# A fused two-layer gated block: another place for the expert products, the transposed expert table and the last selects

**Trace summary.** The page is one execution under the profiler, slowest core; times in us unless marked ns, Lnnn a source line. Parts: engine busy times, 40 slices in busy tenths (PEclk is TensorE's granted clock), DMA queues, the critical chain, the costliest instruction groups (busy, mean ns, idle before and its releaser), DMA issues.

```text
span 79.1 us, 1992 instructions; the slowest of 8 cores (77.8 to 79.1 us)
## 1 busy us (share of the span) xinstructions
PE 68.8 (87%) x551; PEld 55.8 (71%) x551; DVE 59.4 (75%) x278; ACT 46.6 (59%) x85; POOL 32.0 (40%) x45
## 2 busy tenths in 40 slices
PE   1999899997698988989595788999999999999970
PEld 1988679785597976568464463566677979999960
DVE  1463368888848887672989979997899899979640
ACT  0705447699388515635659998895999989000000
POOL 4515600060000003200088999999949924700000
DMA  0778998992000000000000000000000000001001
GB/s 0 208 189 152 248 184 235 340 288 74 16 4 0 8 0 0 0 0 4 0 0 8 0 0 4 4 0 0 0 0 8 0 0 0 0 0 37 0 0 33
DMA packets 5408, 4.05 MB, mean 51 GB/s; under 512 B 277, under 2 KB 5014, under 8 KB 5398
## 3 DMA queue, kind: packets, MB, share of 16 engines
q1 hardware_dynamic: 5110, 3.80, 18.8%
q10 hardware_dynamic: 288, 0.13, 0.6%
HBM read 3.80 MB, written 0.13 MB: 50 GB/s over the span
## 4 chain that ended last, share of the span: by engine, by line
PE 46%; DMA 16%; DVE 8%; issue 8%; SPq 7%; ACT 5%; POOL 4%; DVEq 0%; ACTq 0%; POOLq 0%
DMA down_in<-in_L_ffn_expert_down 16%; PE summed L701 9%; PE work L701 9%; PE ring L685 5%; PE ring L688 4%; PE ring L715 2%; PE summed L715 2%; PE work L730 2%; DVE top L1319 2%; DVE hh L1235 2%; PE ring L641 1%; SPq L295 1%; SPq L285 1%; POOL cand L362 1%; PE work L688 1%
## 5 line engine op out<-in xcount | busy, mean ns | idle before, releaser
L378 POOL TENSOR_TENSOR weight<-sim 128x1024 f32<-128x1024 f32 x6 | 11.3, 1912 | 0.0
L799 ACT ACTIVATE weight<-ring 128x1024 f32<-128x1024 f32 x8 | 8.0, 1018 | 1.4 <-PE ring L688 1.2
L1383 DVE SCALAR_TENSOR_TENSOR weight<-ring,theta,weight 128x1024 f32<-128x1024 f32 x6 | 7.6, 1280 | 1.0 <-ACT weight L799 0.9
L701 PEld LDWEIGHTS summed<-ident,weight 128*128 128x128 f32 x64 | 7.3, 141 | 1.4 <-issue 0.5
L394 POOL TENSOR_TENSOR weight<-weight,mask 128x1024 f32<-128x1024 f32 x3 | 7.2, 2406 | 2.6 <-ACT mask L1005 2.6
L701 PE MATMUL summed<-ident,weight 128*128 128x128 f32 x64 | 8.0, 273 | 0.1
L701 PE MATMUL work<-ident,weight 128*128 128x128 f32 x64 | 7.3, 272 | 0.0
L701 PEld LDWEIGHTS work<-ident,weight 128*128 128x128 f32 x64 | 7.1, 141 | 0.0
L421 PE MATMUL summed<-warm_in 128*128 128x128 bf16 x51 | 5.5, 284 | 1.6 <-DVE warm_in L1052 1.6
L329 POOL TENSOR_TENSOR rstd<-var_eps,mhalf 128x1 f32<-128x1 f32 x2 | 1.2, 602 | 14.0 <-DVE var_eps L1100 14.0
L1383 DVE SCALAR_TENSOR_TENSOR weight<-weight,theta 128x512 f32<-128x512 f32 (+1 forms) x7 | 6.5, 971 | 0.0
(11 more groups left out here) (235 smaller groups left out, 176.1 us busy)
## 6 DMA issues: line engine op xcount, KB each, us to landing
wq_in<-in_L_ffn_wq SPq DMA_DIRECT2D x2, 512.0 KB, 9.8
down_in<-in_L_ffn_expert_down SPq DMA_DIRECT2D x1, 512.0 KB, 12.7
up<-in_L_ffn_expert_up SPq DMA_DIRECT2D x1, 512.0 KB, 13.0
ffn_in<-in_L_ffn_w_gate SPq DMA_DIRECT2D x1, 256.0 KB, 5.2
ffn_in<-in_L_ffn_w_up SPq DMA_DIRECT2D x1, 256.0 KB, 6.9
ffn_in<-in_L_ffn_w_down SPq DMA_DIRECT2D x1, 256.0 KB, 6.7
keys_in<-in_L_ffn_keys SPq DMA_DIRECT2D x1, 256.0 KB, 7.0
xin<-in_x SPq DMA_DIRECT2D x1, 128.0 KB, 3.2
```

What stands on the lines that cost most here:

```text
L378: tt(weight[:, u, :].rearrange("p (i j) -> p i j", j=NK), half[:, 0, :].unsqueeze(2).broadcast_to([P, NK, NK]), half[:, 1, :].unsqueeze(1) ...
L701: last = mm(sums[t][:, c, :], weight[:, u, c * P:(c + 1) * P], ident[:], start=(at == 0 and c % 4 == 0), stop=(at == HEADS - 1 and c % 4 = ...
L799: cp = lambda o, i: nc.scalar.activation(o, i, ACT.Copy)
L1383: stt(w[:, cols], source[:, cols], theta[:, t, h:h + 1], w[:, cols], ALU.is_ge, ALU.mult).then_inc(selected, 1)
```

**Starting point.**

| what | before |
|---|---|
| time, median of 3 runs | 80.35 us (80.13 to 80.50) |
| profiled execution, its own time | 80.82 us |
| its span on core 4, the slowest | 79.1 us (cores 77.8 to 79.1) |
| granted TensorE clock, all cores | 1.00 of full speed |
| busy: TensorE / VectorE / ScalarE / GpSimd | 68.8 / 59.4 / 46.6 / 32.0 us |
| busy 65 to 70 us: TensorE / VectorE | 5.00 / 5.00 us |
| a ScalarE table load (4 in all) | 1.28 us |
| a PSUM copy of one unit by ScalarE | 1.02 us |
| a select of one unit by VectorE | 1.28 us |
| landing of the expert_down table, from its issue | 12.7 us |

**Computes.**

```python
x_norm = x * rsqrt(mean(x * x) + EPS) * norm_w
q = (x_norm @ wq).reshape(B, T, HEADS, 2, DIM_KEY)              # 8 heads, two half keys
sim = einsum('bthpd,hkpd->pbthk', q, keys)                      # 32 scores for each half
# top 16 of the 32 x 32 sums s1[i] + s2[j] of each head; the experts are the 1024 pairs
hidden = gelu(einsum('btd,bthkd->bthk', x_norm, expert_down[final_idx]), approximate=False)
out = einsum('bthk,bthkd->btd', hidden * relu(final_scores), expert_up[final_idx])
x = x + tanh(g_ffn[1]) * out
```

**Modification.**

- The two transposes of expert_down (`turn_down`) and their ScalarE copies go from around the gate and up products to behind the folding of the keys; 12 fillers stand where one transpose group and 5 fillers were, and 18 fillers further on go.
- The last normalisation is done tile by tile, tile 0's ahead of GpSimd's candidates. The expert products are made tile by tile (128 columns each, all eight chunks into `summed`) in four halves among the scores of tile 1, and Gelu takes one tile in one instruction of 128x1024. The Gelu table is loaded ahead of the low split of tile 0.
- Other PSUM slots for units 2 to 7; the split of tile 1 is transposed after unit 7's products and copied after its copy, so ScalarE's copies of tile 0 stand ahead of that copy and of the masks.
- Tile 1's selects run 10, 11, 14, 15, 9, then halves of 12 and 13; the first two quarters of `weigh(1)` and half of its output product go ahead of the last half of unit 13.

```diff
-LAST_HALVES = ((13, 0), (9, 0), (13, 1), (9, 1))
-SELECTS = tuple((u, 0) for u in (2, 3, 4, 5, 6, 7, 14, 10, 11, 15, 12)) + LAST_HALVES
-SUM_ORDER = ((2, 3, 4, 5, 6, 7, 0, 1), (14, 10, 11, 15, 8, 12, 13, 9))
+LAST_HALVES = ((12, 0), (13, 0), (12, 1), (13, 1))
+SELECTS = tuple((u, 0) for u in (2, 3, 4, 5, 6, 7, 10, 11, 14, 15, 9)) + LAST_HALVES
+SUM_ORDER = ((2, 3, 4, 5, 6, 7, 0, 1), (10, 11, 14, 15, 8, 9, 12, 13))
...
-        slots = {u: (work[:], ring[1][:], ring[0][:])[i % 3] for i, u in enumerate(range(2, 8))}
-        slots.update({12: ring[1][:], 13: ring[0][:], 14: ring[1][:], 15: ring[0][:]})
+        slots = {2: work[:], 3: ring[0][:], 4: work[:], 5: ring[1][:], 6: ring[0][:], 7: work[:],
+                 12: ring[0][:], 13: ring[1][:], 14: ring[0][:], 15: ring[1][:]}
...
+            rstd_of_tile(1, 0)
+            normalise(0)
             candidates(0)
-            rstd_of(3)
-            normalise()
+            rstd_of_tile(1, 1)
+            normalise(1)
...
             pe.wait_ge(wqT_ready, 1)
-            turn_down(0)
             pe.wait_ge(keysT_ready, 1)
-            keep_warm(5, bank[1][:, 0:P])
+            keep_warm(12, bank[1][:, 0:P])
             pe.wait_ge(hqT_ready, 1)
             pe.wait_ge(w_mean_ready, 2)
             gate_and_up(0)
             pe.wait_ge(wqT_ready, 2)
             gate_and_up(1)
-
-            turn_down(1)
             fold_keys(0)
             fold_keys(1)
             turn_ternary(bank[1], 2)
             fold_keys(2)
-            keep_warm(18, spare_fold)
+            turn_down(0)
+            turn_down(1)
...
-            def hidden_units(n):
-                if n == 0:
-                    pe.wait_ge(xnT_ready, 1)
-                for k in range(2):
-                    c = 2 * n + k
-                    last = mm(unit_banks[n][:, k * SEQ:(k + 1) * SEQ], downT[:, c * P:(c + 1) * P], xnT[:], ...
+            def hidden_units(t, j):
+                pe.wait_ge(xnT_ready, t + 1)
+                if t == 1:
+                    pe.wait_ge(hidden_ready, 1)
+                for c in range(j * EC // 2, (j + 1) * EC // 2):
+                    last = mm(summed[:, c, :], downT[:, c * P:(c + 1) * P], xnT[:, t * P:(t + 1) * P], ...
...
             turn_xs(1, 1)
+            turn_xn(0)
             less(0, sim_hm[:, 0, :, 1, :], mid_ready, low_mm)
-            keep_warm(5, spare_value)
+            keep_warm(4, spare_sum)
             pe.wait_ge(xsT_ready, T + 2)
             mm(second_sim, xsT[:, 1, P:2 * P], w_sim[:], start=True, stop=True).then_inc(sim_mm, 1)
+            hidden_units(0, 0)
             turn_split(0)
-            keep_warm(14, spare_value)
+            hidden_units(0, 1)
             less(1, sim_hm[:, 1, :, 0, :], sim_hi_ready, rest_mm)
-            turn_xn()
             pe.wait_ge(pick_const, 3)
             pe.wait_ge(up_in, 16)
-            keep_warm(6, ring[0][:, 0:P])
+            turn_xn(1)
             pairs(2)
+            pairs(3)
+            hidden_units(1, 0)
             less(1, sim_hm[:, 1, :, 1, :], mid_ready, low_mm)
-            hidden_units(0)
-            turn_split(1)
-            pairs(3)
-            pe.wait_ge(splitT_ready, 2)
+            hidden_units(1, 1)
+            pe.wait_ge(selected, chosen(2))
             pairs(4)
...
             pairs(14)
-            hidden_units(2)
-            hidden_units(3)
             sum_head(6)
...
+            project_out(0, 0)
+            project_out(0, 1)
+            sum_head(9)
             for u, part in LAST_HALVES:
+                if (u, part) == LAST_HALVES[-1]:
+                    project_out(1, 0)
                 sum_part(u, part, range(part * EC // 2, (part + 1) * EC // 2))
-            project_out(1)
+            project_out(1, 1)
...
             turned_xs(1, 1)
+            normalised(0)
+            load_table(ACT.Gelu)
             low_of(0)
             slack_of(0)
             scores_of(1)
             high_of(1)
             read_split(0)
-            load_table(ACT.Gelu)
-            normalised()
+            hidden_units(0)
+            normalised(1)
+            read_pairs(2)
             mid_of(1)
-            read_pairs(2)
             low_of(1)
-            hidden_units(0)
-            read_split(1)
             read_pairs(3)
+            hidden_units(1)
             read_pairs(4)
             read_pairs(5)
-            hidden_units(1)
             slack_of(1)
             below(0)
             read_pairs(6)
             read_pairs(7)
+            read_split(1)
...
-            select(14)
             select(10)
             select(11)
+            select(14)
+            select(15)
             weigh(0, 0)
-            select(15)
-            select(12)
+            select(9)
+            for u, part in LAST_HALVES[:-1]:
+                select(u, part)
+            weigh(1, 0)
+            weigh(1, 1)
+            select(*LAST_HALVES[-1])
             finish(0)
-            for u, part in LAST_HALVES:
-                select(u, part)
-            for j in range(4):
-                weigh(1, j)
+            weigh(1, 2)
+            weigh(1, 3)
             finish(1)
```

More of the change, by code:

```diff
@@ L105, in flamingo_core @@
         turned_xn = ring[1][:, 512:512 + SEQ]
-        turned_split = [flat_summed.bitcast(BF16), ring[0][:].bitcast(BF16)]
-        slots = {u: (work[:], ring[1][:], ring[0][:])[i % 3] for i, u in enumerate(range(2, 8))}
-        slots.update({12: ring[1][:], 13: ring[0][:], 14: ring[1][:], 15: ring[0][:]})
-        unit_banks = [flat_summed[:, 0:512], flat_summed[:, 512:1024], bank[0], bank[1]]
+        turned_split = [ring[0][:].bitcast(BF16), ring[1][:, 512:NE].bitcast(BF16)]
+        slots = {2: work[:], 3: ring[0][:], 4: work[:], 5: ring[1][:], 6: ring[0][:], 7: work[:],
+                 12: ring[0][:], 13: ring[1][:], 14: ring[0][:], 15: ring[1][:]}
         projected = [summed[:, 0, :], ring[0][:, 0:P]]
@@ L321, in rstd_of, with rstd_of_tile @@
             def rstd_of(nth):
-                pool.wait_ge(ln_eps_added, nth + 1 if nth < 2 else T + 3)
+                pool.wait_ge(ln_eps_added, nth + 1)
                 tt(rstd[:], var_eps[:], mhalf[:], ALU.pow).then_inc(rstd_ready, 1)
-            def rstd_of_tile(t):
-                pool.wait_ge(ln_eps_added, t + 3)
+            def rstd_of_tile(layer, t):
+                pool.wait_ge(ln_eps_added, layer * T + t + 3)
                 tt(rstd[:, t:t + 1], var_eps[:, t:t + 1], mhalf[:, t:t + 1], ALU.pow).then_inc(rstd_ready, 1)
@@ L337, in pick_rows, with normalise @@
                    pick_one[:, 1, :].unsqueeze(1).broadcast_to([P, NK, NK]), ALU.add).then_inc(pick_const, 1)
[L339 to L344, removed]
+            def normalise(t):
+                pool.wait_ge(rstd_ready, T + t + 3)
+                tt(xhat[:, t, :], xs[:, t, :], mv[:, t, 0:1].broadcast_to([P, P]), ALU.subtract).then_inc(xn_centred, 1)
+                pool.wait_ge(xn_centred, t + 1)
+                tt(xhat[:, t, :], xhat[:, t, :], rstd[:, t:t + 1].broadcast_to([P, P]), ALU.mult).then_inc(xhat_ready, 1)
             def gate_scale():
@@ L388, in _ @@
             for t in range(T):
-                rstd_of_tile(t)
+                rstd_of_tile(0, t)
             def masked(u):
@@ L707, in sum_head, with project_out @@
                 sum_part(u, 0, range(EC))
-            def project_out(t):
-                for c in range(EC):
+            def project_out(t, part):
+                for c in range(part * EC // 2, (part + 1) * EC // 2):
                     if c % 2 == 0:
@@ L716, in project_out, with turn_xn @@
                 last.then_inc(out_mm, 1)
[L718 to L722, removed]
-            def hidden_units(n):
-                if n == 0:
-                    pe.wait_ge(xnT_ready, 1)
-                for k in range(2):
-                    c = 2 * n + k
-                    last = mm(unit_banks[n][:, k * SEQ:(k + 1) * SEQ], downT[:, c * P:(c + 1) * P], xnT[:],
-                              start=True, stop=True)
+            def turn_xn(t):
+                pe.wait_ge(xhat_ready, t + 2)
+                turn(turned_xn[:, t * P:(t + 1) * P], xhat[:, t, :], ident[:]).then_inc(xn_turned, 1)
+            def hidden_units(t, j):
[3 more added lines that the diff above has]
+                for c in range(j * EC // 2, (j + 1) * EC // 2):
+                    last = mm(summed[:, c, :], downT[:, c * P:(c + 1) * P], xnT[:, t * P:(t + 1) * P], start=True,
+                              stop=True)
                 last.then_inc(hidden_mm, 1)
@@ L738, in _ @@
             less(0, sim_hm[:, 0, :, 0, :], sim_hi_ready, rest_mm)
-            keep_warm(8, spare_value)
+            keep_warm(8, spare_sum)
             turn_xs(1, 1)
+            turn_xn(0)
             less(0, sim_hm[:, 0, :, 1, :], mid_ready, low_mm)
-            keep_warm(5, spare_value)
+            keep_warm(4, spare_sum)
             pe.wait_ge(xsT_ready, T + 2)
             mm(second_sim, xsT[:, 1, P:2 * P], w_sim[:], start=True, stop=True).then_inc(sim_mm, 1)
```

(80 more changed lines are left out.)

**Predicted.** It saw TensorE without pause from about 55 us and, from 23 to 57 us, short steps waiting on each other across engines. 80.35 less 0.8 (feed-forward) and 0.4 (end, net) gave 79.15 us, range 78.0 to 80.2.

**After the run.** Slower: a run takes 1.5% more time than it did.

| what | before | changed |
|---|---|---|
| time, median of 6 runs each | 80.53 us (80.13 to 81.84) | 81.68 us (81.50 to 82.75) |
| ratio, 95% interval | | 1.0154 (1.0098 to 1.0210) |
| profiled execution, its own time | 80.82 us | 81.66 us |
| its span, slowest core | 79.1 us (core 4) | 79.9 us (core 3) |

The change made the kernel 1.5% slower. Medians here are over all runs; ratios leave out executions in which a core ran at a lower granted clock, so the two differ a little.

A forecast was written before the change was run, and what follows sets the result against it.

The forecast's parts named there:

- the price of the closing: At the end: two weigh steps of about 0.41 us ahead of the last half select hand back about 0.8 us.
- the gain of TensorE: At the end: expert products (1.89 us) move to around 42 to 49 us; TensorE gains 1.2 us, net at the end 0.4.
- the middle: Between feed-forward and end: VectorE's first select about 0.5 us later, absorbed by its later waits (0.18 and 0.69 us).
- seven sums of tile 1: At the end: seven more sums and the first output product stand behind GpSimd's second mask product, ending about 63.8 us.
- The feed-forward part: Feed-forward layer: transposes go behind the gate product, which no longer waits for down_in; it and its chain come about 0.8 us earlier.
- The Gelu table load: In the middle: ScalarE loads the table (1.28 us) and runs a 1024-wide Gelu ahead of its copy for unit 2.
- The way named to the other side: Table load and Gelus delay tile 0's pair copies about 1.5 us, last select waits for TensorE: about 80.9 us; slower 0.10.
- the last select waits for TensorE as well: At the end: second condition of the slower case of about 80.9 us, given no size of its own.

**Why the prediction missed.**

It forecast 79.15 us and named "faster"; the change made the kernel 1.5% slower (ratio 1.0154, interval 1.0098 to 1.0210).

**Main cause.** What made the kernel slower is the closing in halves: two weigh steps ahead of the last half select, and half of the last output product ahead of the last half sum. Taken out of the changed kernel, the ratio to the kernel before went from 1.0154 to 0.9933; put alone into the kernel before, it made 1.0174. In both pairs of traces the stretch from the output product of tile 0 to the last output step differs by 1.60 us (8.10 against 6.50, and 9.85 against 8.25). Without it the changed kernel was slightly faster than the kernel before.

**The step that failed.** Two terms of the sum failed, the price of the closing and the gain of TensorE. On the closing, the prediction saw that the two weigh steps in front of the last half select "hand back about 0.8 us", twice their 0.41 us. It counted only VectorE's work. What it left out is the chain that the new order ties: the weigh steps wait for TensorE's sums (VectorE idle for 1.74 us with the select ready to run), the last half select waits for the weigh steps, the last half sum for the half product, the second pair of weigh steps for that half sum (0.62 us idle), and the second half product for those (0.68 us). Each passing to the other engine costs (0.09 us from TensorE to VectorE and 0.14 us back, in the chain of the kernel with the closing alone), and the two half products took 1.21 and 1.13 us alone where the whole one took 1.99 in a stream. The term measured 1.60 us, 0.8 more than forecast.

**The gain of TensorE, put at 1.2 us.** This is the larger of the two errors. The gain did not come: the moved products and the middle together, forecast at 1.2 us earlier, brought the end 0.12 us later. The expert products did leave the last stage, but TensorE then waited 1.6 us for ScalarE's copies and 0.8 us for the copied split of tile 1, between 54 and 62 us. With the closing put back, the way from the threshold to the end was 14.87 us, 0.67 longer than the 14.20 before, not 1.2 shorter. Moving a ready sum into the longest of those waits changed nothing (14.86 us): behind it the first four sums of tile 1 ran, by their times, in step with VectorE's compares, and the fifth stood behind GpSimd's product with the mask of unit 8 (five sums in 5.81 us, where five took 4.53 without a wait). That product ended 7.30 us after the threshold instead of 6.18, as a ScalarE copy now stood ahead of the mask. How the 0.67 us divides between the two is open. An engine that was busy throughout was taken for the only bound; it was one of three that ended close together. The forecast also counted seven sums of tile 1 behind GpSimd's second product, where both kernels have eight.

**The feed-forward part, put at 0.8 us by the gate product no longer standing behind the expert table.** The size is about right, and in part by luck. Alone in the kernel before, this part gave a ratio of 0.9873 (0.9816 to 0.9931), about 1.0 us. On the slowest core the gate product starts 0.79 us after the start of the rounded activations instead of 1.69, as forecast. But only two of the eight cores waited about 1 us for that table, and one 0.42 us; on the other five there was no such wait. What those five gained is 0.45 us from the rounded activations to the last output step, 0.32 us of it ahead of ScalarE's silu of the gate product (1.26 us after the start of the rounded activations instead of 1.58), because ScalarE's copy of the transposed table no longer stands in front of it, which the forecast didn't name. The term came near its size because the traced core was one with a late table.

**The middle, expected 0.5 us later and absorbed.** Wrong in sign: counted from the gate product, the first select of tile 0 started at 25.08 us instead of 25.70 (25.38 with the transposes alone moved). From the silu to the threshold of tile 1 it took 40.18 us, against 40.71 with the transposes alone, 0.53 us less. The Gelu table load was expected to push the copies; it ran from 39.12 to 40.40 us while TensorE made the scores of tile 1 (39.18 to 40.26 us), so it pushed less than its length. And TensorE's wait of 1.26 us for GpSimd's normalised tokens, ahead of the products of unit 2, is gone from the trace; that this made the middle shorter is argued, not tested. The 0.53 us was lost again in the longer end.

**The way named to the other side**, every copy of tile 0 1.5 us late, is not what happened: the threshold of tile 1 came 1.47 us earlier than before. But "the last select waits for TensorE as well" in the same sentence is the part of it that came true, through the weigh steps in front of that select. Its 80.9 us can't be added up from what it names: 1.5 us on top of 79.15 is 80.65, and the wait has no price.

The sum by runs: the transposes moved, -1.3%; the rest without the closing, +0.6% (0.9933 against 0.9873, intervals overlapping, and 0.9872 on another chip, so not told from nothing); the closing, +2.2% (1.0154 against 0.9933). That gives the 1.5%. The same from the traces, from the rounded activations to the last output step, on a core whose table landed in time: 56.63 us before, 0.45 less by the transposes, 0.12 more by the rest, 1.60 more by the closing, 57.90 us.

**What to carry to other kernels.**

Cutting the end of a kernel into halves pays only where a half can run while the other engine is busy with something else; where each half waits for the other engine's half, the order in the lists turns overlap into a relay. Before splitting, write down for each piece what it waits for, and look for a piece that is ready but stands behind one that isn't. Work taken off a full engine returns time only down to the next engine that ends beside it. A copy that isn't urgent shouldn't stand ahead of a mask that is, in the same list; no run here tried that order. And before a wait for a transfer is priced, look at it on every core: here it stood at about 1 us on two of eight.

**What the runs showed of the hardware.**

A compare of VectorE on SBUF operands is stretched beside a GpSimd product that was already running. In the changed kernel:

```profile
60.23 2.35 POOL L393 TENSOR_TENSOR weight<-weight,mask 128x1024 f32<-128x1024 f32 x1 [0.26 <-ACT mask L1004]
...
61.43 2.23 DVE L1386 SCALAR_TENSOR_TENSOR weight<-weight,theta 128x1024 f32<-128x1024 f32 x1
```

The compare of unit 11, of the same form, took 1.27 us; this one overlapped GpSimd's product by 1.15 us (61.43 to 62.58) and took 0.96 us more. A compare that reads PSUM took 1.27 us beside GpSimd's next product. The Trainium skill, "SBUF — State Buffer", section "Who interferes with whom", says that a VectorE instruction with two SBUF inputs contends with a GpSimd instruction that reads SBUF, that the port pair they share is an exclusive lock, and that the order of issue decides which of them is blocked. The trace agrees: the second to start was held for 0.96 of the 1.15 us, and a compare with one input in PSUM was spared. With a compare that reads PSUM put first (2.47 us for the two others instead of 3.43) the kernel's time stayed where it was, 81.65 against 81.68 us, but VectorE then waited 0.77 us for a copy.

The transfer of the expert_down table (512 KB, one on each core) landed 10.4 to 12.7 us after its issue in one execution of the kernel before. The core where it took 12.7 us was the slowest.
